# Rows of slots 10 and 11 loaded ahead of the remaining experts' weights in a macaron layer on one core

## Chip, cores and metric

The kernel runs on one core of a Trainium2 chip. The metric is device time in microseconds (us) of one execution, as the median of several. Lower is better.

## What is computed

The input is 4 sequences of 1024 tokens with 256 features, all in float32. A mixture-of-experts block is added to it with factor 0.5, then a recurrent attention layer, then the same mixture-of-experts block again:

```python
x = x + 0.5 * ffn(layernorm(x), w1, w2, router_w)
x = x + attn(layernorm(x), ...)
x = x + 0.5 * ffn(layernorm(x), w1, w2, router_w)

# ffn: 8 experts, 2 of them for each token, inner width 512
probs = softmax(x @ router_w.T)
topk_weights, selected = top_k(probs, 2)
for e in range(8):
    ew = sum(topk_weights * (selected == e))
    h = x @ w1[e].T
    out += ((h[:, 512:] * silu(h[:, :512])) @ w2[e].T) * ew
```

## The kernel before

`macaron` runs three stages one after the other: `ffn_first`, `attn` and `ffn_second`. Both mixture-of-experts stages use the same routine, `experts`, and the change touches what it is given by the two stages.

Routing writes a row for each pair of a token and one of its experts into a scratch table `xs` in device memory, sorted by expert. Each row is 260 float32 wide: 256 features and 4 numbers that say where the result belongs and with what weight. The table is then worked through in 71 **slots** of 128 rows, each slot with one expert. The order of the slots comes from a small table: first the full tiles of expert 0, then those of expert 1, and so on. In `ffn_second` this holds for the first 40 slots, made from the first three quarters of the tokens, which were routed during `attn`. The last quarter is routed beside the first slots, and the rest of the table follows.

Five engines work on each slot m. Each of them runs its own list of instructions in order:

- SyncE (SP, its queue is SPq) issues loads. `load` (L814 to L819) reads the number of the tile from the table (`value_load`, L818) and issues the DMA of 128 rows from `xs` (L819). For slots 12 and up it first waits until the transposes of slot m - 2 are done (L816) and until the weights of the rows of slot m - 2 were worked out (L817). Slots 0 to 9 have a buffer each (`ffn_ahead`, in `ffn_first` spent parts of `ffn_x`), slots 10 and up alternate between the two `ffn_tile` buffers. So the loads of slots 0 to 11 wait for nothing.
- TensorE (PE), in step m: `turn_rows` transposes slot m + 1 (L853), `up` multiplies slot m by the expert's two halves of w1 (L865, 16 matmuls each), `down` multiplies slot m - 1 by w2 (L875, 8 matmuls). During some steps it also does a part of the routing of the last quarter (L380, L397), in `ffn_second` in steps 7 to 11. `down` of slot m waits for `ffn_yout` of slot m - 1 (L873).
- ScalarE (ACT), in step m: copies the transposed rows out of PSUM (L940), SiLU (L946), then `fetch` copies the gate half of the next slot's w1 into a small buffer (L808). `fetch` waits until that expert's weights have landed.
- VectorE (DVE), in step m: the product of the halves (L991), `fetch` of the up half (L808), then `weigh` of slot m - 1 (L983, L985), which writes `ffn_place` and `ffn_yout`, then `meta` of slot m + 1 (L971 to L974), which works out the weights of the rows. `weigh` of slot m waits until the scatter of slot m - 2 has landed (L981).
- GpSimd (POOL): adds `ffn_yout` of slot m into the output rows with an indirect DMA (L1053). Each such scatter waits until the one before has landed in full (L1051).

The weights of an expert are 1 MB (w1t, L754) and 0.5 MB (w2t, L755). `Weights.load` waits, before each expert, until the one before it has landed.

In `ffn_first`, weights of experts 0 to 3 are loaded before the first rows. In `ffn_second`, only those of expert 0 are. What SyncE issues next is written out in the two functions `next_sync`. In `ffn_second` GpSimd starts only when the constants of the routing are there (`first_gpsimd`, L673); these are issued in `next_sync`, after rows of slots 2 to 9 and after the four loads of `ffn_x`.

Of the kernel before, what the change touches and what calls it, by code (L numbers as in the profile page):

```python
# [28 lines left out]
AHEAD = 10  # L29
# [33 lines left out]
def clear(nc, sems):  # L63

    nums = sorted(s.num for s in sems)
    starts = [n for i, n in enumerate(nums) if i == 0 or nums[i - 1] != n - 1]
    ends = [n for i, n in enumerate(nums) if i == len(nums) - 1 or nums[i + 1] != n + 1]
    runs = [range(a, b + 1) for a, b in zip(starts, ends)]
    with nc.Block() as block:

        @block.sync
        def _(sp):
            for x in runs[0::3]:
                sp.sem_clear(x)

        @block.scalar
        def _(act):
            for x in runs[1::3]:
                act.sem_clear(x)

        @block.vector
        def _(dve):
            for x in runs[2::3]:
                dve.sem_clear(x)
# [47 lines left out]
class Routing(Counting):  # L132
# [31 lines left out]
    @staticmethod  # L164
    def load(sp, lasting, cst, s_cst):
        for n in ("lower", "ones", "row", "part"):
            sp.dma_start(lasting[n][:, :], cst[n]).then_inc(s_cst, 16)  # L167
# [358 lines left out]
def ffn_first(nc, tag, x_in, x1, a, xs, pool_sems):  # L526

    with ExitStack() as ctx:
# [39 lines left out]
            sp.wait_ge(s_copy, 16 * BATCH * LEAD)  # L568

        def next_sync(sp, load):  # L570
            for m in range(2, AHEAD):
                load(m, m % 2)
            wts.load(sp, a, range(READY, EXPERTS))
            for m in range(AHEAD, AHEAD + 2):
                load(m, m % 2)

        def first_vector(dve):
            dve.wait_ge(s_cst, 16 * 6)
# [34 lines left out]
        def first_gpsimd(pool):  # L613
            pool.wait_ge(s_cst, 16 * 6)
            table.empty(pool, empty, lasting["part"][:, 0:1])
            for g in range(LEAD):
# [4 lines left out]
        spent = [t[:, :, :].rearrange("p i d -> p (i d)") for t in x[0:LEAD]]  # L621
        ahead = [spent[m % LEAD][:, m // LEAD * XW:(m // LEAD + 1) * XW] for m in range(AHEAD)]
        first = Front(first_sync, next_sync, first_vector, first_scalar, first_tensor, first_gpsimd)
        late = Late(r, CHOSEN, x[CHOSEN], s_x[CHOSEN], s_cst, 16 * 6, s_init, SPARE_TILES, empty, 16 * TOPK * GT * LEAD,
                    [LEAD, CHOSEN], Slots(None, None, 0, 1, 6, 8, 9, 13))
# [4 lines left out]
def ffn_second(nc, tag, a, table, x2, out, xs, pool_sems):  # L630

    with ExitStack() as ctx:
        sems = []

        def sb(name, shape, dt=F32):
            return ctx.enter_context(nc.sbuf_tensor(f"{tag}_{name}", shape, dt))

        def sem(name):
            sems.append(ctx.enter_context(nc.semaphore(f"{tag}_{name}")))
            return sems[-1]  # L640

        psum = [ctx.enter_context(nc.psum_tensor(f"{tag}_bank{i}", [P, 512], F32)) for i in range(8)]
        ident, rw, s_copy = sb("ident", [P, P]), sb("rw", [P, KCH, EXPERTS]), sem("copy")
        s_id, s_cst, s_x, s_init = sem("id"), sem("cst"), sem("x"), sem("init")
        x, empty = sb("x", [P, GT, DIM]), sb("empty", [P, XW])
        lasting = Routing.lasting(sb, a)
        table.room(sb, sem)
        r = Routing(table, lasting, sb, sem, (psum[0:2], [late_gate(psum)], [late_counts(psum)]), rw, ident,
                    [sb("rows", [P, GT, XW])], [sb("slot_u", [P, TOPK, GT], U32)])

        def first_sync(sp):
            wts.load(sp, a, range(1))
            sp.dma_start(ident[:, :], a["ident"]).then_inc(s_id, 16)

        def next_sync(sp, load):
            sp.wait_ge(wts.s, 32)
            for m in range(2, AHEAD):
                load(m, m % 2)
            for b in range(BATCH):
                sp.dma_start(x[:, 2 * b:2 * b + 2, :], token_rows(x2, b * SEQ + CHOSEN * PT, PT // P)).then_inc(s_x, 16)  # L660
            sp.dma_start(rw[:, :, :], a["rwt"]).then_inc(s_cst, 16)
            Routing.load(sp, lasting, a, s_cst)
            wts.load(sp, a, range(1, EXPERTS))
            for m in range(AHEAD, AHEAD + 2):
                load(m, m % 2)

        def first_scalar(act):
            act.preload_act_table_set("silu_and_others")

        def first_tensor(pe):  # L670
            pe.wait_ge(s_id, 16)

        def first_gpsimd(pool):  # L673
            pool.wait_ge(s_cst, 16 * 5)
            table.empty(pool, empty, lasting["part"][:, 0:1])
            pool.wait_ge(s_x, 16 * BATCH)

        def copy_out(sp):
            for g in range(GROUPS):
                rows = slice(g * TOKENS // GROUPS, (g + 1) * TOKENS // GROUPS)  # L680
                sp.dma_start(out[rows, :].rearrange("(p i) d -> p (i d)", p=P),
                             x2[rows, :].rearrange("(p i) d -> p (i d)", p=P)).then_inc(s_copy, 16)
            sp.wait_ge(s_copy, 16 * GROUPS)

        wts = Weights(sb, sem)
        first = Front(first_sync, next_sync, None, first_scalar, first_tensor, first_gpsimd)
        late = Late(r, 0, x, s_x, s_cst, 16 * 5, s_init, 0, empty, 16 * TOPK * GT * PASSES,
                    [0], Slots(2, 4, 6, 7, 12, 14, 15, 19))
        ahead = [sb(f"ahead{i}", [P, XW])[:, :] for i in range(AHEAD)]
        experts(nc, sb, sem, psum, a, ident, table, wts, xs, x2, pool_sems, first, late, ahead, copy_out)  # L690
        clear(nc, sems)


def late_gate(psum):
    return psum[7][:, 0:GT * EXPERTS]


def late_counts(psum):
    return psum[7][:, P:P + GT * EXPERTS], psum[7][:, 2 * P:2 * P + GT * EXPERTS]
# [58 lines left out]
def token_rows(t, first, count):  # L758

    return t[first:first + count * P, :].rearrange("(i p) d -> p i d", p=P)  # L760
# [1556 lines left out]
```

## Time and profile before

| | us |
|---|---|
| median of 3 runs | 2022.26 |
| lowest and highest run | 2020.98, 2032.61 |
| the profiled execution | 2036.49 |
| its span, first to last instruction | 2034.3 |

The profile is of one execution, and it took 14.2 us more than the median. Times inside it are microseconds from the start of its span. "Busy" counts an engine's own instructions; the stretch before an instruction in which its engine stood still is given in brackets, with what ended it. SPq rows are the issue of a DMA, not its transfer.

### The profile page before, as it was taken

What the parts mean: (1) busy time and instruction counts of PE and PEld (TensorE: products, weight loads), DVE (VectorE), ACT (ScalarE), POOL (GpSimd) and SP (SyncE); (2) the same over time, 40 slices, a digit from 0 to 9 for tenths busy, and PEclk for the clock granted to TensorE, in tenths of its full rate; (3) what the DMA queues carried; (4) which work ended last, traced back from release to release, by engine and by line L of the source; (5) the groups of instructions that cost most, each with busy time, mean ns of one, the idle gap of its engine ahead of it and who ended that gap; (6) DMA issues with size and microseconds to landing.
All of it is one profiled execution on the core that took longest, in us unless ns stands there. A gap on an engine that the chain in (4) does not pass through costs nothing. (4 is left out here: it accounts for less than half of the span.)

```text
span 2034.3 us, 68500 instructions
## 1 busy us (share of the span) xinstructions
PE 1535.9 (76%) x26124; PEld 1293.7 (64%) x26125; DVE 1168.8 (57%) x3491; ACT 782.2 (38%) x1805; POOL 751.1 (37%) x976
## 2 busy tenths in 40 slices
PE   4599999996656469555776736786557789999995
PEld 3499999995244355343653525544445679999994
DVE  6546444443277785667766596757767336444442
ACT  1243333331465234553335543356523233333331
POOL 2454322222083341661514625318334122622222
PEclk9999999998777698676787767877759889999997
DMA  9454333222101000010000001000100553433224
GB/s 295 164 158 87 71 50 49 47 47 43 41 9 46 27 16 21 7 49 22 21 21 4 24 29 37 21 6 10 44 6 16 186 168 48 89 70 50 47 47 109
DMA packets 86441, 116.95 MB, mean 57 GB/s; under 512 B 13832, under 2 KB 77008, under 8 KB 84176
## 3 DMA queue, kind: packets, MB, share of 16 engines
q1 hardware_dynamic: 58928, 77.14, 12.6%
q0 software_dynamic: 27360, 37.80, 10.5%
q8 instruction: 93, 1.52, 0.3%
q14 instruction: 60, 0.49, 0.1%
HBM read 64.88 MB, written 54.21 MB: 59 GB/s over the span
## 5 line engine op out<-in xcount | busy, mean ns | idle before, releaser
L1053 POOL DMA_INDIRECT x<-ffn_yout,ffn_place x142 | 222.2, 1565 | 525.8 <-DVE ffn_yout L985 462.4
L991 DVE TENSOR_TENSOR ffn_inner<-ffn_inner,ffn_bank 128x512 f32<-128x512 f32 x142 | 97.5, 686 | 355.7 <-PE ffn_bank L865 349.9
L865 PE MATMUL ffn_bank<-ffn_tileT,ffn_gate_now 128*128 128x128 f32 x2272 | 281.5, 278 | 0.0
L865 PE MATMUL ffn_bank<-ffn_tileT,ffn_up_now 128*128 128x128 f32 x2272 | 278.0, 276 | 0.0
L875 PE MATMUL ffn_bank<-ffn_w,ffn_inner 128*128 x1136 | 269.0, 380 | 1.7 <-DVE ffn_yout L985 1.7
L865 PEld LDWEIGHTS ffn_bank<-ffn_tileT,ffn_gate_now 128*128 128x128 f32 x2272 | 269.7, 195 | 0.1
L865 PEld LDWEIGHTS ffn_bank<-ffn_tileT,ffn_up_now 128*128 128x128 f32 x2272 | 266.4, 193 | 0.0
L946 ACT ACTIVATE ffn_inner<-ffn_bank 128x512 f32<-128x512 f32 x142 | 84.8, 597 | 470.2 <-PE ffn_bank L865 459.9
L875 PEld LDWEIGHTS ffn_bank<-ffn_w,ffn_inner 128*128 128x128 f32 x1136 | 205.0, 191 | 24.7 <-issue 2.7
L808 ACT COPY ffn_gate_now<-ffn_w 128x1024 f32 x142 | 148.4, 1045 | 31.0 <-issue 23.5
L808 DVE COPY ffn_up_now<-ffn_w 128x1024 f32 x142 | 98.8, 696 | 53.3 <-issue 42.2
L1766 PE MATMUL at_bank<-pass_right,pass_left 32*32 32x48 f32 x3072 | 55.7, 239 | 79.5 <-DVE pass_right L1636 53.7
L1766 PEld LDWEIGHTS at_bank<-pass_right,pass_left 32*32 32x32 f32 x3072 | 50.5, 134 | 95.7 <-issue 95.7
L414 POOL DMA_INDIRECT xs<-ffn_rows,ffn_slot_u x80 | 80.2, 1002 | 60.1 <-DVE ffn_slot_u L327 36.7
L414 POOL DMA_INDIRECT xs<-at_kept_rows,at_kept_slots x64 | 73.7, 1152 | 64.2 <-POOLq L1590 45.9
L2151 PE MATMUL at_bank<-pass_kq,at_S 32*32 32x48 f32 x3072 | 59.2, 229 | 30.0 <-DVE at_S L2238 20.7
L2151 PEld LDWEIGHTS at_bank<-pass_kq,at_S 32*32 32x32 f32 x3072 | 50.3, 123 | 39.8 <-issue 39.7
L2122 POOL TENSOR_TENSOR pass_kq<-at_qb,at_eg 128x128 f32 (+1 forms) x96 | 42.0, 456 | 84.7 <-DVE pass_Rt L2221 84.7
L2159 PE MATMUL at_wide<-pass_R,pass_tu 32*32 32x32 f32 x3072 | 49.3, 206 | 26.5 <-issue 12.8
L985 DVE TENSOR_SCALAR ffn_yout<-ffn_bank,ffn_weight 128x256 f32<-128x256 f32 x142 | 67.5, 476 | 0.2 <-issue 0.2
L2168 PE MATMUL at_bank<-pass_ar,pass_U 32*32 32x48 f32 x3072 | 60.8, 226 | 6.4 <-issue 3.0
L2159 PEld LDWEIGHTS at_wide<-pass_R,pass_tu 32*32 32x32 f32 x3072 | 40.6, 118 | 36.5 <-issue 35.8
(497 smaller groups left out, 3088.4 us busy)
## 6 DMA issues: line engine op xcount, KB each, us to landing
ffn_w<-in_w1t_dram SPq DMA_DIRECT2D x16, 1024.0 KB, 5.2
ffn_tile<-xs SPq DMA_DIRECT2D x122, 130.0 KB
ffn_w<-in_w2t_dram SPq DMA_DIRECT2D x16, 512.0 KB, 6.3
ffn_x<-in_x_dram SPq DMA_DIRECT2D x16, 256.0 KB, 4.6
x<-ffn_x SPq DMA_DIRECT2D x16, 256.0 KB, 5.9
pass_xa<-x SPq DMA_DIRECT2D x12, 256.0 KB, 3.2
pass_xr<-x SPq DMA_DIRECT2D x12, 256.0 KB, 2.7
x<-pass_xr SPq DMA_DIRECT2D x12, 256.0 KB, 2.1
```

The costliest lines, as they stand in the source:

```text
L414: pool.indirect_dma_start(xs, bass.IndirectOffsetOnAxis(ap=slot_u[:, c, i:i + 1], axis=0), rows[:, i, :], None).then_inc(s_scat, 16)
L808: copy(half_now[half][b][:, :, :], src.rearrange("p e k f -> p (e k) f")).then_inc(s_now[half], 1)
L865: t = pe.matmul(bank[:, i * P:(i + 1) * P], half_now[half][b][:, k, i * P:(i + 1) * P], rowsT[b][:, k * P:(k + 1) * P], start=(k == 0), st ...
L875: t = pe.matmul(p_y, inner[b][:, k * P:(k + 1) * P], w2[:, bass.ds(e * 1024 + k * DIM, DIM)], start=(k == 0), stop=(k == ICH - 1))
L946: act.activation(inner[b][:, :], p_g[b][:, :], ACT.Silu).then_inc(s_silu, 1)
L985: dve.tensor_scalar(yout[b][:, :], p_y, weight[b][:, 0:1], None, ALU.mult).then_inc(s_ys, 1)
L991: dve.tensor_tensor(inner[b][:, :], inner[b][:, :], p_u[b][:, :], ALU.mult).then_inc(s_act, 1)
L1053: pool.indirect_dma_start(total, bass.IndirectOffsetOnAxis(ap=place[b][:, 0:1], axis=0), yout[b][:, :], None, compute_op=ALU.add).then_inc ...
L1766: t = pe.matmul(bank[r, uu * 2 * RW:(uu + 1) * 2 * RW], lo[r, u0 + uu, :, :].rearrange("p l c -> p (l c)"), hi[r, u0 + uu, :, :].rearrange ...
L2151: tiles(lambda c, r: pe.matmul(b_p[f][r, c, 0:KQ], S[r, ch + c, :], kq[b][r, ch + c, :], start=(c == 0), stop=False, skip_group_check=True ...
L2159: tiles(lambda c, r: pe.matmul(b_u[f][r, c * HD:(c + 1) * HD], tu[b][r, ch + c, :], R[f][r, c, :], start=True, stop=True)).then_inc(s_u[f], 1)
L2168: tiles(lambda c, r: pe.matmul(b_p[f][r, c, SUB:RO], U[f][r, c, :], ar[b][r, ch + c, :], start=False, stop=(c == HC - 1), skip_group_check ...
```

## The change

Both `next_sync` functions issue the loads of slots 10 and 11 right behind those of slots 2 to 9. Before, they stood at the end, behind the weights of the experts that were still to come. No load is added or dropped, and no wait is changed.

```diff
@@ ffn_first
         def next_sync(sp, load):
-            for m in range(2, AHEAD):
+            for m in range(2, AHEAD + 2):
                 load(m, m % 2)
             wts.load(sp, a, range(READY, EXPERTS))
-            for m in range(AHEAD, AHEAD + 2):
-                load(m, m % 2)
@@ ffn_second
         def next_sync(sp, load):
             sp.wait_ge(wts.s, 32)
-            for m in range(2, AHEAD):
+            for m in range(2, AHEAD + 2):
                 load(m, m % 2)
             for b in range(BATCH):
                 sp.dma_start(x[:, 2 * b:2 * b + 2, :], token_rows(x2, b * SEQ + CHOSEN * PT, PT // P)).then_inc(s_x, 16)
             sp.dma_start(rw[:, :, :], a["rwt"]).then_inc(s_cst, 16)
             Routing.load(sp, lasting, a, s_cst)
             wts.load(sp, a, range(1, EXPERTS))
-            for m in range(AHEAD, AHEAD + 2):
-                load(m, m % 2)
```

AHEAD is 10, READY is 4, EXPERTS is 8.

## Rows read from the trace of the kernel before

**Rows 1.** The page, busy time of each engine over the span.
```profile
PE 1535.9 (76%) x26124; PEld 1293.7 (64%) x26125; DVE 1168.8 (57%) x3491; ACT 782.2 (38%) x1805; POOL 751.1 (37%) x976
```

**Rows 2.** Busy time by stretch; after the engines PEclk, DMA share, GB/s.
```profile
1660.00:1670.00 10.00, 10.00 (x58) 9.79 (x59) 2.57 (x8) 2.13 (x4) 1.68 (x2) 0.71 0.14 17
...
1652.00:1653.00 1.00, 0.00 (x0) 0.00 (x0) 0.00 (x0) 0.00 (x0) 0.00 (x0) 0.57 0.68 123
```

**Rows 3.** Waits from 1660 to the end: total us, times, longest.
```profile
PE ffn_bank L853 <- DMA ffn_tile<-xs: 9.4, 1, 9.4
```

**Rows 4.** Timeline of SyncE's queue in ffn_second: start, us, engine, line.
```profile
1591.98 13.05 SPq L819 DMA_DIRECT2D ffn_ahead<-xs  x10
...
1609.67 0.43 SPq L167 DMA_DIRECT2D ffn_part<-in_part_dram  x1
...
1653.00 0.33 SPq L754 DMA_DIRECT2D ffn_w<-in_w1t_dram  x1
...
1654.56 41.84 SPq L819 DMA_DIRECT2D ffn_tile<-xs  x7
```

**Rows 5.** The chain that ended last, in order of time, at those loads.
```profile
1610.62 6.75 DMA ffn_w<-in_w2t_dram
...
1653.85 0.27 SPq L818
1654.56 5.35 DMA ffn_tile<-xs
```

**Rows 6.** Timeline of TensorE, steps 8 to 11 of ffn_second.
```profile
1647.28 1.99 PE L875 MATMUL ffn_bank<-ffn_w,ffn_inner 128*128 x8
...
1649.91 0.64 PE L380 MATMUL ffn_bank<-ffn_ident,ffn_rows 128*128 128x128 f32 x4
1659.96 0.69 PE L853 MATMUL ffn_bank<-ffn_ident,ffn_tile 128*128 128x128 f32 x2 [9.41 <-DMA ffn_tile<-xs]
...
1666.57 1.89 PE L875 MATMUL ffn_bank<-ffn_w,ffn_inner 128*128 x8
...
1673.37 1.89 PE L875 MATMUL ffn_bank<-ffn_w,ffn_inner 128*128 x8
...
1676.38 0.38 PE L853 MATMUL ffn_bank<-ffn_ident,ffn_tile 128*128 128x128 f32 x2
...
1680.17 1.89 PE L875 MATMUL ffn_bank<-ffn_w,ffn_inner 128*128 x8
```

**Rows 7.** Timeline of GpSimd in ffn_second.
```profile
1613.48 0.31 POOL L438 MEMSET ffn_empty<- 128x260 f32 x1 [38.15 <-DMA ffn_part<-in_part_dram]
...
1614.70 1.79 POOL L1053 DMA_INDIRECT x<-ffn_yout,ffn_place  x1 [0.47 <-issue]
...
1638.61 1.55 POOL L1053 DMA_INDIRECT x<-ffn_yout,ffn_place  x1 [4.87 <-DVE ffn_yout L985]
1647.18 1.55 POOL L1053 DMA_INDIRECT x<-ffn_yout,ffn_place  x1 [7.03 <-DVE ffn_yout L985]
1654.49 1.55 POOL L1053 DMA_INDIRECT x<-ffn_yout,ffn_place  x1 [5.76 <-DVE ffn_yout L985]
1661.74 1.55 POOL L1053 DMA_INDIRECT x<-ffn_yout,ffn_place  x1 [5.71 <-issue]
```

**Rows 8.** Timeline of VectorE in step 7 of ffn_second.
```profile
1646.49 0.15 DVE L983 CAST ffn_place<-ffn_place_f 128x1 uint32<-128x1 f32 x1 [3.57 <-DMA x<-ffn_yout,ffn_place]
...
1647.33 0.22 DVE L974 SCALAR_TENSOR_TENSOR ffn_weight<-ffn_first,ffn_ahead 128x1 f32<-128x1 f32 x1
```

**Rows 9.** DMA issues from 1580 to 1700: count, KB each, median us to landing.
```profile
ffn_ahead<-xs SPq DMA_DIRECT2D x10, 130.0 KB, 2.1
```

**Rows 10.** Timeline of ScalarE, the gate copy for slot 5 of ffn_second.
```profile
1623.32 1.05 ACT L808 COPY ffn_gate_now<-ffn_w 128x1024 f32 x1
```

**Rows 11.** Timelines in ffn_first: load of slot 10, and its transposes.
```profile
121.28 52.88 SPq L819 DMA_DIRECT2D ffn_tile<-xs  x7
...
143.72 0.38 PE L853 MATMUL ffn_bank<-ffn_ident,ffn_tile 128*128 128x128 f32 x2
```

## Prediction

> **What bounds the kernel now.** I read the page first: TensorE is busy 76% of the span, more than any other engine [rows 1]. That is an average over three stages and says nothing of two loads, so I went to the places where those loads stand: SyncE's queue, then the waits, then the timelines of the engines around them.
>
> In `ffn_second` the order of issue is: ten loads of rows (slots 0 to 9), `ffn_x`, the constants, then the weights of experts 1 to 7, the last of them at 1653.00, and only then, at 1654.56, the load of slot 10 [rows 4]. TensorE had come to the transposes of slot 10 long before. Its last work of step 8 begins at 1649.91; the transposes start at 1659.96, after 9.41 us of standing still that the landing of `ffn_tile` ends [rows 6]. This is the only wait of its kind up to the end [rows 3], and the chain of waits shows it as a transfer of 5.35 us, issued behind the weights of expert 7 [rows 5]. The gap has a tail: the granted clock is 0.57 in the slice 1652 to 1653, the start of a fall to the half level (1.2 GHz), and 0.71 on average over the next 10 us of work [rows 2]. From the transposes to the next `down` takes 6.61 us there (1659.96 to 1666.57), against 3.79 at full clock (1676.38 to 1680.17) [rows 6]. The tail costs 6.61 - 3.79 = 2.82 us.
>
> In `ffn_first` the load of slot 10 is issued at 121.28 and its rows are transposed at 143.72 [rows 11]. It has 22 us of slack.
>
> A second chain lies just below TensorE's in `ffn_second`. GpSimd starts at 1613.48, when the last constant has landed, and its first scatter is at 1614.70 [rows 7]. Each scatter waits for the landing of the one before. At 1646.49 VectorE's `ffn_place` of slot 6 had waited 3.57 us for the landing of the scatter of slot 4 [rows 8]; TensorE's `down` of slot 7 starts 0.79 us behind it, at 1647.28 [rows 6]. So by step 8 the scatters already set TensorE's pace, barely.
>
> **The change part by part.**
>
> *ffn_first.* Two loads move ahead of the weights of experts 4 to 7. Nothing is saved, since the loads were hidden. The weights come later by two loads; priced by the slower loads of `ffn_second` that is at most 2.6 us. Counting the reference's own routing on its inputs, experts 0 to 3 have 3 + 3 + 4 + 4 = 14 full tiles here, so expert 4 is first needed by slot 14, four steps behind the transposes at 143.72 and over 20 us behind the last weight's issue, which lies before 121.28 [rows 11]. The cover is ample. Cost: 0.
>
> *ffn_second, removed.* The load of slot 10 is issued some 45 us earlier. Were nothing else to change, TensorE would go on where the wait began. In step 10 the transposes start 3.01 us after `down` (1673.37 to 1676.38) [rows 6]; behind `down` of slot 7 at 1647.28 that is 1650.3 instead of 1659.96, and with the tail the gain is 9.7 + 2.8 = 12.5 us. This is the upper bound of the gain.
>
> *ffn_second, added in front.* Ten loads take 13.05 us of SyncE's time [rows 4], 1.305 each, so everything behind slots 10 and 11 is issued 2.61 us later: `ffn_x`, the constants, and each expert's weights, as a chain in which each waits for the last. Two things hang on it.
>
> First, weights. Expert 1 lands at 1610.62 + 6.75 = 1617.37 [rows 5], so at 1619.98 after. By the same count of the routing, expert 0 has 5 full tiles among the first 40 slots (736 rows of the first three quarters), so slot 5 is the first of expert 1, and its copy on ScalarE is at 1623.32 [rows 10]. Slack 3.3 us; the later experts have more. Cost 0. If that cover were gone, the cost would be at most the delay itself, 2.6 us.
>
> Second, GpSimd. Its start moves from 1613.48 to 1616.09, the first scatter to 1617.31 [rows 7]. The scatters run one behind another through the whole stream of weights, and the stream shifts with them, so I shift the chain as a whole. The landing of a scatter is read from the start of the next less 0.69 us (1647.18 on GpSimd against 1646.49 on VectorE) [rows 7, 8]. That gives the landings of the scatters of slots 4, 5 and 6: 1646.49, 1653.80, 1661.05 before, 1649.10, 1656.41, 1663.66 after.
>
> Now TensorE step by step, with 0.79 from landing to `down`, 3.01 from `down` to the next transposes, and 3.79 from those to the next possible `down`:
>
> - `down` of slot 7: 1649.10 + 0.79 = 1649.9; transposes of slot 10, whose rows are there: 1652.9.
> - `down` of slot 8: 1656.7 by TensorE, 1656.41 + 0.79 = 1657.2 by the scatter. So 1657.2; transposes of slot 11: 1660.2.
> - `down` of slot 9: 1664.0 by TensorE, 1664.45 by the scatter. So 1664.45; transposes of slot 12: 1667.5 by TensorE.
> - The load of slot 12 waits for the weights of the rows of slot 10. They are ready 1.06 us after `ffn_place` (1646.49 to 1647.33 + 0.22 [rows 8]), so at 1663.66 + 1.06 = 1664.7. Then 0.71 us to issue (1653.85 to 1654.56 [rows 5]) and 2.1 us to land [rows 9], as the weights of expert 7 are through by then: 1667.5. Just in time.
> - `down` of slot 10: 1667.5 + 3.79 = 1671.3, where before it is 1680.17 [rows 6]. The scatter of slot 7 starts 0.69 behind the landing of 6, at 1664.35. Even with the 6.56 us that the scatter of slot 6 took to land (1654.49 to 1661.05) it would release `down` at 1671.7; without weights in the way I take it to be no bound. Both ends kept: 0 to 0.4.
>
> Sum: 1680.17 - 1671.3 = **8.9 us gained**. Seen from the bound: 12.5, less 2.6 for the late start of the scatters, less 1.0 of small further waits. Behind it both kernels run the same steps with everything resident, TensorE setting the pace, so the gain stays.
>
> The delay of GpSimd also shows earlier, through `weigh` in steps 3 to 6 and through the routing's work on ScalarE in step 5. Such a stall is at most 2.6 us, and it lies in time that TensorE later spends waiting for the scatter anyway. It could cost if the clock fell in it: one step of 6.61 instead of 3.79, of which the later waits take back most. I allow 1 us for it.
>
> One page bears on the size of the scatter. A landed scatter takes 6.56 us in this stream [rows 7]. By the Trainium skill, page "DMA: Bandwidth & Descriptors", section "Anatomy of one DMA — SWDGE (gpsimd) path", such a DMA takes about 2.0 us and bytes over 436 GB/s; for the 128 KB of `ffn_yout` that is an estimate of 2.3 us, and the sum would be the full 12.5 us. The trace disagrees here, with 6.56 us, so the sum goes by the trace.
>
> The profiled execution took 2036.49 us around its span of 2034.3; the median is 14.2 less. I subtract the gain from either: span 2025.4, median 2022.26 - 8.9 = **2013.4 us**.
>
> **The rivals.**
>
> *A: the full gain.* The scatters are no bound: they land faster once TensorE does not stand still, or the slow one of slot 4 does not come again (it took from 1638.61 to 1646.49 [rows 7, 8], 7.9 us against the 6.56 of slot 6). For it: the scatters are queued behind one another and not behind TensorE, and one slow transfer may be chance. Against it: VectorE visibly waits for one. Price: 2022.3 - 12.5 = 2009.8; with only slot 4's 1.3 us back, 2012.
>
> *B: the stall moves to slot 12.* Its load is issued while weights still stream and takes 5.35 us instead of 2.1, or the scatter of slot 6 lands late and holds back both `down` and this load. Then slot 12 is 3.3 us late, and if the clock falls, up to 2.8 more. Gain 8.9 - 3.3 = 5.6 to 2.8; time 2017 to 2019.5. Against it: the last weights are issued at 1653.00 + 2.6 and take some 6.4 us, so they are gone when that load is due at 1665.4.
>
> *C: no effect.* The wait is filled by another one of equal length, or the profiled stall is absent in the timed runs. Time 2022. Against it: I find no other wait near 9 us behind this one.
>
> *D: slower.* The scatters, started 2.6 us later and in closer competition with weights and the next loads of rows, take longer each. Six of them (slots 0 to 5) stand between 1617.3 and `down` of slot 8. Today that takes 1653.80 - 1614.70 = 39.1 us, 6.5 each. It decides from the point where `down` of slot 8 is no earlier than today's 1666.57, which is 8.1 us each; at 8.6 each the kernel is 3 us slower, 2025. Against it: the same stream runs beside them today. For it: that one took 7.9.
>
> **How the numbers follow.** The forecast, gain 8 to 10: 0.50. A, gain 10 to 12.5: 0.22. B: 0.16. C: 0.08. D: 0.04. The predicted time is that of the likeliest, 2013.4. The range leaves out C and D and the late end of B, and on the other side goes to the full gain with 1.5 us for the scatter of medians: 2008.3 to 2018.5. One per cent is 20.2 us, about what a measurement of this kernel can tell from no change. No case comes near it on the fast side, and D would need 11 us per scatter on the slow side. Faster by over 1%: 0.02. Within 1%: 0.96. Slower by over 1%: 0.02.
>
> **What would show it.** The load of slot 10 issued near 1605 and no wait of TensorE for `ffn_tile` there; clock 1.0 through 1650 to 1670; the first scatter near 1617.3; VectorE's `ffn_place` of slot 6 near 1649.1; transposes of slot 10 near 1653, `down` of slot 10 near 1671.3. In `ffn_first` nothing moves but the weights of experts 4 to 7. The prediction is wrong if the first scatter does not move, if the scatters' pace changes, or if slots 11 to 13 show a wait for their rows.

## The result

| | before | after |
|---|---|---|
| median of 20 runs each, us | 2027.56 | 2022.16 |
| lowest and highest | 2020.98, 2035.36 | 2015.15, 2030.67 |
| ratio after to before | | 0.9961, 95% interval 0.9949 to 0.9974 |
| span of the profiled execution | 2034.3 | 2013.0 |

The change gains 0.39% with an interval of 0.26 to 0.51%, that is 7.9 us (5.3 to 10.3) of 2027.56. The two medians lie 5.4 us apart, just inside that interval. The forecast was 8.9 us. The predicted time, 2013.4, and its range up to 2018.5 were too low all the same: they stood on a median of three runs, 2022.26, which twenty runs put at 2027.56.

The two spans differ by 21.3 us, and most of that is not the change; the execution profiled after is also the fastest of its twenty. I cut both executions at two issues of SyncE: the first load of attention and the first weights of `ffn_second`. From the timeline of SyncE's queue, before and then after:

```profile
505.41 1.93 SPq L1141 DMA_DIRECT2D begin_xa<-x  x4
...
1589.62 0.36 SPq L754 DMA_DIRECT2D ffn_w<-in_w1t_dram  x1
```

```profile
502.83 1.93 SPq L1137 DMA_DIRECT2D begin_xa<-x  x4
...
1574.32 0.36 SPq L750 DMA_DIRECT2D ffn_w<-in_w1t_dram  x1
...
1576.69 13.04 SPq L815 DMA_DIRECT2D ffn_ahead<-xs  x10
1590.50 1.99 SPq L815 DMA_DIRECT2D ffn_tile<-xs  x2
...
1596.48 0.43 SPq L167 DMA_DIRECT2D ffn_part<-in_part_dram  x1
...
1605.54 0.33 SPq L750 DMA_DIRECT2D ffn_w<-in_w1t_dram  x1
...
1612.99 0.33 SPq L750 DMA_DIRECT2D ffn_w<-in_w1t_dram  x1
...
1619.64 0.33 SPq L750 DMA_DIRECT2D ffn_w<-in_w1t_dram  x1
...
1626.20 0.33 SPq L750 DMA_DIRECT2D ffn_w<-in_w1t_dram  x1
...
1635.54 0.33 SPq L750 DMA_DIRECT2D ffn_w<-in_w1t_dram  x1
...
1642.35 0.33 SPq L750 DMA_DIRECT2D ffn_w<-in_w1t_dram  x1
...
1652.00 45.21 SPq L815 DMA_DIRECT2D ffn_tile<-xs  x9
```

(Lines behind the change are numbered 4 lower in the kernel after: L853 is L849 there, L865 is L861, and so on.)

`ffn_first` and what is before it took 505.4 and 502.8 us, which is not the change either, as second_only, with `ffn_first` as it was, has 502.7. Attention took 1084.2 and 1071.5, `ffn_second` 444.7 and 438.7. Attention, whose code is the same, makes 12.7 of the 21.3 us; in the ten later profiles it takes from 1075 to 1088 us in kernels that all leave it alone. So I read the change from `ffn_second` alone: 6.0 us in this pair. To lay the two side by side, 15.30 us is added to each time of after.

The rows of after that answer to [rows 6], TensorE in `ffn_second`:

```profile
1619.42 0.41 PE L849 MATMUL ffn_bank<-ffn_ident,ffn_ahead 128*128 128x128 f32 x2 [2.91 <-ACT ffn_tileT L936]
...
1639.67 0.38 PE L849 MATMUL ffn_bank<-ffn_ident,ffn_tile 128*128 128x128 f32 x2
...
1654.66 0.44 PE L849 MATMUL ffn_bank<-ffn_ident,ffn_tile 128*128 128x128 f32 x2 [0.71 <-DMA ffn_tile<-xs]
1658.51 1.89 PE L871 MATMUL ffn_bank<-ffn_w,ffn_inner 128*128 x8
```

The load of slot 10 is issued at 1590.50, 1605.8 laid beside before, and the 9.41 us before its transposes are gone (the second row). In their place stand a wait of 2.91 us before those of slot 7, which was not there before, and one of 0.71 us for the rows of slot 12. `down` of slot 10 starts at 1658.51, which is 1673.81 laid beside before; there it was 1680.17 [rows 6]. The forecast had 1671.3. Most of these 2.5 us are there at `down` of slot 7 already: 1636.56, or 1651.86 laid beside before, against 1649.9.

The wait of 2.91 us comes through ScalarE. Its reciprocal root for the routing (L331) waited for the moments (the mean and variance of each token's features), and SiLU of slot 5 stands behind it. Timeline of ScalarE, after:

```profile
1609.54 1.28 ACT L922 ACT_TABLE_LOAD   x1
1615.71 0.21 ACT L331 ACTIVATE ffn_rstd<-ffn_var 128x8 f32<-128x8 f32 x1 [4.88 <-DVE ffn_var L192]
...
1617.47 0.60 ACT L942 ACTIVATE ffn_inner<-ffn_bank 128x512 f32<-128x512 f32 x1
```

VectorE was late with the moments because it stood at `ffn_place` until a scatter had landed. Its timeline, then GpSimd's (which answers to [rows 7]):

```profile
1606.28 0.15 DVE L979 CAST ffn_place<-ffn_place_f 128x1 uint32<-128x1 f32 x1 [0.68 <-DMA x<-ffn_yout,ffn_place]
...
1613.72 0.15 DVE L979 CAST ffn_place<-ffn_place_f 128x1 uint32<-128x1 f32 x1 [2.71 <-DMA x<-ffn_yout,ffn_place]
...
1620.38 0.15 DVE L979 CAST ffn_place<-ffn_place_f 128x1 uint32<-128x1 f32 x1 [0.74 <-DMA x<-ffn_yout,ffn_place]
...
1626.99 0.15 DVE L979 CAST ffn_place<-ffn_place_f 128x1 uint32<-128x1 f32 x1 [0.29 <-DMA x<-ffn_yout,ffn_place]
...
1635.77 0.15 DVE L979 CAST ffn_place<-ffn_place_f 128x1 uint32<-128x1 f32 x1 [3.55 <-DMA x<-ffn_yout,ffn_place]
...
1643.08 0.15 DVE L979 CAST ffn_place<-ffn_place_f 128x1 uint32<-128x1 f32 x1 [4.28 <-issue]
```

```profile
1600.40 0.31 POOL L438 MEMSET ffn_empty<- 128x260 f32 x1 [40.38 <-DMA ffn_part<-in_part_dram]
...
1601.63 1.64 POOL L1049 DMA_INDIRECT x<-ffn_yout,ffn_place  x1 [0.47 <-issue]
```

Two things are to be seen here. GpSimd's first scatter is at 1601.63, or 1616.93 laid beside before, against a forecast of 1617.31. And each of VectorE's waits ends 0.2 to 0.8 us behind an issue of the next expert's weights on SyncE: 1606.28 behind 1605.54, 1613.72 behind 1612.99, 1620.38 behind 1619.64, 1626.99 behind 1626.20, 1635.77 behind 1635.54, 1643.08 behind 1642.35. SyncE issues at the moment the weights before have landed. So one scatter lands with the weights of each expert. The forecast had shifted the scatters as a chain with a pace of its own.

The trace of before shows the same, and the prediction did not read it there. `ffn_place` of slot 6 at 1646.49 [rows 8] and of slot 7 at 1653.79 stand 0.2 and 0.8 us behind the issues at 1646.25 and 1653.00 [rows 4]. SyncE's queue, then VectorE, before:

```profile
1646.25 0.33 SPq L754 DMA_DIRECT2D ffn_w<-in_w1t_dram  x1
```

```profile
1653.79 0.15 DVE L983 CAST ffn_place<-ffn_place_f 128x1 uint32<-128x1 f32 x1 [4.27 <-issue]
```

TensorE's clock fell behind this gap. Busy time by stretch (after the engines: PEclk, DMA share, GB/s):

```profile
1620.00:1622.00 2.00, 2.00 (x12) 2.00 (x11) 0.96 (x5) 0.00 (x0) 0.92 (x1) 0.53 0.73 160
```

The granted clock is 0.53, near the half level (1.2 GHz), after 2.91 us of standing still. From the first matmul of `up` to `down` this step takes 5.20 us (1619.66 to 1624.86) against 3.58 in the step before (1611.03 to 1614.61), so the clock cost 1.6 us more.

### The profile page after: what moved, and what is told of

It is laid out like the page before. It is cut to its first block and busy times, and to the rows that moved or that the text cites. A ratio compares the mean times of both kernels' runs of the same rounds, so it can differ in the third digit from the quotient of the medians.

```text
span 2013.0 us, 68500 instructions
## 1 busy us (share of the span) xinstructions
PE 1527.1 (76%) x26124; PEld 1286.0 (64%) x26125; DVE 1170.5 (58%) x3491; ACT 782.5 (39%) x1805; POOL 752.5 (37%) x976
## 5 line engine op out<-in xcount | busy, mean ns | idle before, releaser
L861 PE MATMUL ffn_bank<-ffn_tileT,ffn_gate_now 128*128 128x128 f32 x2272 | 281.2, 278 | 0.0
L861 PE MATMUL ffn_bank<-ffn_tileT,ffn_up_now 128*128 128x128 f32 x2272 | 278.1, 276 | 0.0
L861 PEld LDWEIGHTS ffn_bank<-ffn_tileT,ffn_gate_now 128*128 128x128 f32 x2272 | 269.3, 194 | 0.2
L861 PEld LDWEIGHTS ffn_bank<-ffn_tileT,ffn_up_now 128*128 128x128 f32 x2272 | 266.5, 193 | 0.0
L871 PEld LDWEIGHTS ffn_bank<-ffn_w,ffn_inner 128*128 128x128 f32 x1136 | 205.0, 190 | 25.1 <-issue 3.1
L804 ACT COPY ffn_gate_now<-ffn_w 128x1024 f32 x142 | 148.4, 1045 | 30.9 <-issue 23.5
L1982 PE MATMUL at_bank<-at_ident,pass_a_sb 128*128 128x128 f32 x72 | 16.8, 424 | 66.3 <-issue 51.4
```

The source lines that it names most:

```text
L804: copy(half_now[half][b][:, :, :], src.rearrange("p e k f -> p (e k) f")).then_inc(s_now[half], 1)
L861: t = pe.matmul(bank[:, i * P:(i + 1) * P], half_now[half][b][:, k, i * P:(i + 1) * P], rowsT[b][:, k * P:(k + 1) * P], start=(k == 0), st ...
L871: t = pe.matmul(p_y, inner[b][:, k * P:(k + 1) * P], w2[:, bass.ds(e * 1024 + k * DIM, DIM)], start=(k == 0), stop=(k == ICH - 1))
```

## The experiments

Their verdicts rest on `ffn_second`, from the issue of expert 0's weights to the end of the span, since attention alone moves by more than the effect. Each is one profiled execution, and four of them run the same `ffn_second` (changed kernel, after_again, after_third, second_only): they span 433.0 to 438.7 us. A difference smaller than that is not shown by one execution; what the experiments can show is the order and the times of single steps. Ratios are against the kernel before, in whole executions.

| kernel | ffn_second, us | ratio, 95% interval |
|---|---|---|
| before | 444.7 | |
| first_only | 442.2 | 1.0000, 0.9981 to 1.0019 |
| changed kernel | 438.7 | 0.9961, 0.9949 to 0.9974 |
| after_again | 434.4 | 0.9939, 0.9914 to 0.9963 |
| after_third | 433.0 | 0.9964, 0.9946 to 0.9983 |
| second_only | 434.2 | 0.9970, 0.9953 to 0.9987 |
| rows_behind_constants | 433.9 | 0.9954, 0.9933 to 0.9974 |
| constants_early | 433.8 | 0.9966, 0.9945 to 0.9986 |
| gpsimd_late | 440.0 | 0.9985, 0.9968 to 1.0003 |
| weights_spread | 434.0 | 0.9970, 0.9952 to 0.9989 |
| expert2_held | 433.0 | 0.9962, 0.9946 to 0.9978 |
| half_waits | 449.5 | 1.0022, 0.9999 to 1.0044 |

### Which stage gains

first_only has the two loads moved in `ffn_first` alone, second_only in `ffn_second` alone.

```diff
 # first_only, in ffn_second's next_sync (second_only: the same in ffn_first's)
-            for m in range(2, AHEAD + 2):
+            for m in range(2, AHEAD):
                 load(m, m % 2)
 ...
+            for m in range(AHEAD, AHEAD + 2):
+                load(m, m % 2)
```

> Only ffn_first has the two loads moved; ffn_second is as before. Theory (the loads of ffn_first were hidden): no change against the kernel before, within 1 us; ffn_second takes about 444.7 us again, with the 9.4 us wait for ffn_tile. Rival (part of the gain comes from ffn_first): 2 us or more faster, and the stretch from the first rows' issue to begin_xa shorter than the 420.7 us of before.

> Only ffn_second has the two loads moved. Theory: all of the gain, 6 to 9 us against the kernel before, with ffn_second at about 438.7 us as in the changed kernel. Rival (ffn_first has a share): 2 us or more less gain than the full change.

first_only is level with before, and TensorE waits in `ffn_second` again, 8.78 us of the 9.4 expected (its timeline):

```profile
1650.45 0.69 PE L851 MATMUL ffn_bank<-ffn_ident,ffn_tile 128*128 128x128 f32 x2 [8.78 <-DMA ffn_tile<-xs]
```

second_only has the gain, 6 us of the total by its ratio. Its `ffn_second` took 434.2 us and not the expected 438.7. The two loads of `ffn_first` bring nothing and cost nothing: from the first rows' issue to begin_xa it takes 420.7 us in before, 420.4 in first_only, and 420.9 both in second_only and in the changed kernel. first_only also shows the spread of `ffn_second` with the old order: 442.2 against 444.7 us. In the old order expert 5's weights took 9.1 us from issue to the next issue in the profile of before and 8.0 in this one.

### Is it the late start of GpSimd

rows_behind_constants moves only the two loads behind the constants; constants_early moves `ffn_x` and the constants ahead of the rows of slots 4 to 11.

```diff
 # rows_behind_constants
-            for m in range(2, AHEAD + 2):
+            for m in range(2, AHEAD):
                 load(m, m % 2)
 ...
             Routing.load(sp, lasting, a, s_cst)
+            for m in range(AHEAD, AHEAD + 2):
+                load(m, m % 2)
             wts.load(sp, a, range(1, EXPERTS))
 # constants_early
-            for m in range(2, AHEAD + 2):
+            for m in range(2, 4):
                 load(m, m % 2)
 ...
             Routing.load(sp, lasting, a, s_cst)
+            for m in range(4, AHEAD + 2):
+                load(m, m % 2)
             wts.load(sp, a, range(1, EXPERTS))
```

> As the changed kernel, but in ffn_second the loads of slots 10 and 11 stand behind ffn_x and the constants, still ahead of the weights of experts 1 to 7. GpSimd then starts as early as before; the weights stay 2.6 us late. Theory (the late start of the chain of scatters costs, by way of VectorE's wait in step 4 and ScalarE's reciprocal root in step 5): first scatter 2.6 us earlier than in the changed kernel, TensorE's wait before the transposes of slot 7 falls from 2.9 us to 1 us or less, and ffn_second takes 434.5 to 436.5 us, 2 to 4 us less than the 438.7 of the changed kernel. Rival (the late weights cost it, not the scatters): 438.7 us stays.

> As the changed kernel, but ffn_x and the constants of ffn_second are issued behind the rows of slots 2 and 3, ahead of those of slots 4 to 11. GpSimd can start about 8 us earlier than in the changed kernel, so its first scatter waits only for its data. Theory (the chain of scatters is the second bound): TensorE waits for no scatter and not for slot 12's rows, and ffn_second takes 432 to 433.5 us, the 12.5 us of the upper bound less at most 0.5; total 11 to 12.5 us faster than the kernel before. Rival (scatters are slower for another reason and bind at any start): 435 us or more, with VectorE's wait for the scatter of slot 4 still 3 us.

Both reached about 433.9 us, so the first expectation was missed by 0.6 us to the good and the second by 0.3 to the bad. Both lie within what the changed kernel itself does, 433.0 to 438.7, so the times alone decide nothing; constants_early gained 6.9 us in all by its ratio, not the 11 to 12.5 expected. The reason given for both fell. In constants_early GpSimd was ready at 1595.9, and this is what its scatters did (timeline of GpSimd, then of SyncE's queue):

```profile
1600.91 1.64 POOL L1051 DMA_INDIRECT x<-ffn_yout,ffn_place  x1 [5.04 <-issue]
1609.83 2.08 POOL L1051 DMA_INDIRECT x<-ffn_yout,ffn_place  x1 [7.28 <-DMA x<-ffn_yout,ffn_place]
1618.07 1.56 POOL L1051 DMA_INDIRECT x<-ffn_yout,ffn_place  x1 [6.16 <-DVE ffn_yout L983]
```

```profile
1608.84 0.33 SPq L752 DMA_DIRECT2D ffn_w<-in_w1t_dram  x1
...
1616.71 0.33 SPq L752 DMA_DIRECT2D ffn_w<-in_w1t_dram  x1
```

The first scatter starts 2.3 us earlier than in rows_behind_constants (21.4 us behind the start of `ffn_second` against 23.7), takes 8.9 us to the next, and that one 8.2. The third then starts 38.6 us behind the start of the stage, in rows_behind_constants 38.4. An earlier start is given back in full: the scatters wait for the weights of expert 1 and expert 2 to go through. The wait before the transposes of slot 7 is not gone, and in constants_early VectorE still waits up to 3.3 us for a scatter, as the rival had it. TensorE in rows_behind_constants, then in constants_early:

```profile
1622.93 0.41 PE L851 MATMUL ffn_bank<-ffn_ident,ffn_ahead 128*128 128x128 f32 x2 [1.21 <-ACT ffn_tileT L938]
```

```profile
1623.06 0.41 PE L851 MATMUL ffn_bank<-ffn_ident,ffn_ahead 128*128 128x128 f32 x2 [1.51 <-ACT ffn_tileT L938]
```

Laid beside the four executions of the changed `ffn_second`, this wait follows the end of expert 2's weights and not the start of GpSimd. Times are us from the issue of expert 0's weights:

| | GpSimd starts | expert 2's weights in | wait before slot 7 |
|---|---|---|---|
| after_again | 24.2 | 35.7 | none |
| after_third | 24.8 | 36.3 | 0.65 |
| rows_behind_constants | 22.5 | 37.0 | 1.21 |
| constants_early | 15.6 | 37.2 | 1.51 |
| second_only | 25.3 | 37.3 | 1.65 |
| changed kernel | 26.1 | 38.7 | 2.91 |

### One scatter for each expert's weights

gpsimd_late pushes the other way: GpSimd alone waits until expert 1's weights are in.

```diff
 # ffn_second, first_gpsimd
             pool.wait_ge(s_x, 16 * BATCH)
+            pool.wait_ge(wts.s, 64)
```

> As the changed kernel, but GpSimd in ffn_second also waits for expert 1's weights before its first scatter, so it starts about 5 us later. Theory (each scatter lands with the end of the weights of one expert, one scatter per expert): the first scatter lands with expert 2's weights instead of expert 1's, the whole chain is one expert later, 6.5 to 7.5 us, TensorE waits in steps 4 to 9 and ffn_second takes 440 to 446 us. Rival (scatters take some 6.5 us each from whenever they start): the chain is 5 us later, ffn_second 437 to 440 us. Second rival (scatters bound nothing): 434 to 438.7 us as in the changed kernel.

Timelines of SyncE's queue, VectorE and TensorE:

```profile
1624.43 0.33 SPq L751 DMA_DIRECT2D ffn_w<-in_w1t_dram  x1
```

```profile
1624.90 0.15 DVE L980 CAST ffn_place<-ffn_place_f 128x1 uint32<-128x1 f32 x1 [6.62 <-DMA x<-ffn_yout,ffn_place]
```

```profile
1625.69 3.36 PE L872 MATMUL ffn_bank<-ffn_w,ffn_inner 128*128 x8 [3.56 <-DVE ffn_yout L982]
```

The issue at 1624.43 is that of expert 3's weights, so expert 2's have just landed, and the first scatter lands 0.5 us behind them. It is one expert later than in the other kernels, as the theory has it. But it is also 6.5 us behind its start at 1618.42, which is what the rival says, and the 440.0 us lie at the lower edge of the theory's range and the upper edge of the rival's. The shift of the chain speaks for the theory: the first scatter starts 4.4 us later than in the mean of the four executions of the changed `ffn_second` (30.9 against 26.5 us into the stage), the third 6.5 us later (44.9 against 38.4). In these steps TensorE waits only twice, 3.56 us at this `down` and 2.53 before slot 7, and not in each of the steps 4 to 9. The rival that scatters take 6.5 us from any start falls with constants_early, where the first took 8.2, and with weights_spread below.

### Taking the stream away

weights_spread issues only experts 1 and 2 in one go and the others behind rows of later slots. half_waits (built on rows_behind_constants) keeps the order but never has more than one piece of an expert's weights in flight.

```diff
 # weights_spread, ffn_second (the loop of loads in experts then starts at slot 24)
-            wts.load(sp, a, range(1, EXPERTS))
+            wts.load(sp, a, range(1, 3))
+            for m in range(AHEAD + 2, 24):
+                load(m, m % 2)
+                if m % 2 == 0 and 12 <= m <= 20:
+                    wts.load(sp, a, [m // 2 - 3])
 # half_waits, Weights.load, from expert 1 of ffn_second on
             ...a["w1t"][e]).then_inc(self.s, 16)
+            if halves:
+                sp.wait_ge(self.s, 32 * e + 16)
```

> As the changed kernel, but in ffn_second only the weights of experts 1 and 2 are issued in one go; those of 3 to 7 follow behind the rows of slots 12, 14, 16, 18 and 20. Theory (the stream of weights is what makes scatters land late): from the third scatter to the one of slot 6 they land within 4.5 us of their start, not 5.7 to 7.9, and VectorE's ffn_place of slots 5 to 7 waits for none; TensorE is then held up later, since the rows of slots 13, 15, 17, 19 and 21 are queued behind 1.5 MB of weights: about 5.4 us to land, a wait of up to 3 us at each, so ffn_second takes 436 to 450 us. Rival (scatters are slow by themselves): 6.5 us each with no stream beside them.

> As the kernel with the rows of slots 10 and 11 behind the constants, but w2t of an expert is issued only when its w1t has landed, so there is never more than 1 MB in flight. Theory (a scatter lands when the weights issued ahead of it are through): scatters land behind each 1 MB or 0.5 MB piece, 3.5 to 5.5 us after their start, and TensorE's wait in step 6 is gone; but the stream takes 7 x 1.5 to 2 us more, ends near 62 us behind the first instead of 48, and the load of slot 12 lands 3 to 8 us late. ffn_second: 434 to 442 us. Rival (they need their 6.5 us whatever is in flight): scatters stay at 6.5 us and it gets slower by the same late rows.

The scatters of weights_spread from slot 2 on, timeline of GpSimd:

```profile
1624.79 1.56 POOL L1053 DMA_INDIRECT x<-ffn_yout,ffn_place  x1 [5.34 <-DVE ffn_yout L985]
1629.40 2.02 POOL L1053 DMA_INDIRECT x<-ffn_yout,ffn_place  x1 [3.05 <-issue]
1634.50 1.55 POOL L1053 DMA_INDIRECT x<-ffn_yout,ffn_place  x1 [3.08 <-DMA x<-ffn_yout,ffn_place]
1639.15 1.89 POOL L1053 DMA_INDIRECT x<-ffn_yout,ffn_place  x1 [3.10 <-DMA x<-ffn_yout,ffn_place]
1644.04 1.55 POOL L1053 DMA_INDIRECT x<-ffn_yout,ffn_place  x1 [3.00 <-DMA x<-ffn_yout,ffn_place]
1648.62 1.55 POOL L1053 DMA_INDIRECT x<-ffn_yout,ffn_place  x1 [3.02 <-DMA x<-ffn_yout,ffn_place]
```

With no weights beside them they follow each other every 4.6 to 5.1 us, so each lands in about 3.9 to 4.4. That is an estimate: it takes off the prediction's 0.69, which was read where VectorE stands between the landing and the next start. That is below TensorE's 5.5 us a step, and VectorE waits for none of them. The scatter is not slow by itself. The other half of the expectation was wrong: the rows of slot 13 and so on did not come late behind 1.5 MB of weights. Their load was due only one step later, at 1662.51 against the weights' issue at 1656.30, and landed in 2.2 us (the median of such loads there). TensorE waited 1.35 us before slot 7, behind a scatter that ran beside expert 2's weights. `ffn_second` took 434.0 us, better than expected and no better than the changed kernel.

In half_waits the scatters are 4.6 to 5.4 us apart in the middle of the stream, as the theory says. The second one is not: it starts at 1620.00 and lands 7.1 us later, long after the piece that was in flight at its start (through at 1621.84). TensorE's wait before slot 7 is 1.16 us, not gone. But an expert now takes 9.3 us, 2.5 more than in rows_behind_constants and not 1.5 to 2; the last one is issued 15.8 us later, and the wait before rows moves to slot 12 (TensorE):

```profile
1678.99 0.69 PE L853 MATMUL ffn_bank<-ffn_ident,ffn_tile 128*128 128x128 f32 x2 [14.05 <-DMA ffn_tile<-xs]
```

At 449.5 us its `ffn_second` is slower than that of before, and outside what was expected of it. The whole kernel can't be told from before: the interval of its ratio reaches down to 0.9999.

### What is left

expert2_held is weights_spread with the rows of slots 10 and 11 behind the constants and expert 2's weights held back, so that only the first scatter has a stream beside it. after_again and after_third are the changed kernel again.

```diff
             wts.load(sp, a, range(1, 2))
+            sp.wait_ge(r.s_stat, GT)
+            wts.load(sp, a, range(2, 3))
```

> ffn_x and constants stand ahead of the rows of slots 10 and 11, expert 1's weights follow, expert 2's are held until VectorE has taken the statistics in step 3, and those of 3 to 7 follow behind the rows of slots 12 to 20. So only the first scatter runs beside a stream. Theory (all that is left of the gain's shortfall is scatters that land with weights): TensorE waits less than 0.3 us before the transposes of slot 7 and less than 0.5 for the rows of slot 12, ffn_second takes 432 to 433.3 us, 1 to 2 us less than the best 433.8 to 434.4 so far. Rival (the rest is something else): 433.8 us or more. Against the kernel before 10 to 13 us faster.

> The changed kernel once more, for the spread of its own stages. ffn_second took 438.7 us in one execution of it and 434.2 us in one of the kernel with only ffn_second changed, which runs the same ffn_second. Theory (the 438.7 us held one slow transfer of weights that made TensorE wait 2.9 us and lose its clock): between 434 and 439 us, nearer 434 if no single expert's weights take over 7.5 us. Rival (the two differ by what is ahead of them): 438.7 us again with weights of 6.5 us each. Against the kernel before: 6 to 10 us faster.

> The changed kernel a third time, beside the one above on the same chip. ffn_second 434 to 435 us if each expert's weights take 6.2 to 7.3 us, up to 439 with a slow one; before the transposes of slot 7 TensorE waits 0.2 to 3 us, more the later the second scatter lands. Against the kernel before 6 to 11 us faster.

In expert2_held TensorE has no wait before slot 7 and none for slot 12's rows, and is busy throughout (busy time by stretch):

```profile
1640.00:1700.00 60.00, 60.00 (x470) 57.80 (x469) 30.89 (x99) 24.44 (x41) 15.00 (x9) 1.00 0.54 146
```

`ffn_second` takes 433.0 us there, within what was expected: 11.6 us less than in before, near the upper bound of 12.5. The total gains 0.38%, 7.7 us, less than the 10 to 13 I had expected of it, with an interval from 4.5 to 11. after_third reaches 433.0 as well, with a wait of 0.65 us before slot 7; after_again 434.4, with 1.00 us for the rows of slot 12. after_again gained 12 us by its ratio (7 to 17), after_third 7; 6 to 10 and 6 to 11 were expected. So the changed kernel spans 433.0 to 438.7 us, and what differs between its executions is how the weights of experts 1 and 2 and then 5 happen to go through. In its slowest profile expert 1's took 8.6 us from issue to the next issue (1596.96 to 1605.54), in after_third 6.9. Why one expert's 1.5 MB at times takes 1.5 to 3 us longer was not tried.

No version beats the changed kernel by more than its timing can tell: the ratios from 0.9939 to 0.9970 overlap.

## Where the prediction was right, and where it was not

Times in us from the issue of expert 0's weights, forecast and measured:

| | before | forecast | changed kernel | after_again | after_third | second_only |
|---|---|---|---|---|---|---|
| first scatter starts | 25.1 | 27.7 | 27.3 | 25.5 | 26.6 | 26.5 |
| `ffn_place` of slot 6 | 56.9 | 59.5 | 61.5 | 57.1 | 56.7 | 58.3 |
| transposes of slot 10 | 70.3 | 63.3 | 65.4 | 61.0 | 61.0 | 62.2 |
| transposes of slot 12 | 86.8 | 77.9 | 80.3 | 75.7 | 74.6 | 76.5 |
| `down` of slot 10 | 90.6 | 81.7 | 84.2 | 79.6 | 78.5 | 80.4 |

- **What bounded the kernel.** Right. The wait for slot 10's rows was real; the whole gain lies in `ffn_second`, none in `ffn_first`.
- **The upper bound, 12.5 us.** Right in size. The best profiles reach 11.6 us against the 444.7 of before.
- **The sum, 8.9 us.** Four profiles of the new order (438.7, 434.4, 433.0, 434.2) average 435.1 us, two of the old (444.7, 442.2) 443.5: 8.4 us. The timed gain is 7.9. The size was right, but for a reason that is only half true.
- **"The scatters run one behind another ..., so I shift the chain as a whole."** This step failed. I took the late constants to move the scatters by 2.61 us. They are tied to the end of each expert's weights: an earlier start gained nothing in constants_early, and in gpsimd_late a start 4.4 us later put the third scatter 6.5 us later. The term was too large as well. Against the mean of the two executions of the old order the first scatter came 0.4 to 2.2 us later, not 2.61, and the first weights behind the constants 1.1 to 1.9. The forecast came near in part by luck: the two loads delay the constants and the weights alike, and the weights' own spread, which it did not have, falls on both sides of it. In the profiled execution `ffn_place` of slot 6 came at 1635.77, or 1651.07 laid beside before, against 1649.10 forecast; in after_again at 1641.20, or 1646.67.
- **"Such a stall is at most 2.6 us ... I allow 1 us."** Mis-sized. It measured 2.91 us in the profiled execution and TensorE's clock fell with it; in after_again it is gone, in others 0.65 to 1.65 us. The 438.7 us lie 4.3 to 5.7 above the other three, and 3.2 to 4.4 of it is there at `down` of slot 7 (62.2 us into the stage against 59.1, 58.0 and 57.8). Two things bring `down` there within 0.2 us of each other: TensorE's own path, with the stall and 1.6 us of slower clock and no wait behind them, and the scatter of slot 4, which lands with the slow weights of expert 5 (1626.20 to 1635.54). They lie over each other and do not add up; what either would cost alone no run shows.
- **Slot 12's rows "just in time".** Off by little: 0.71 us late, 1.00 in after_again, 0.58 in second_only, not at all in after_third. This is a small form of rival B, and one of the signs that the prediction named for being wrong.
- **The weights of expert 1, cost 0.** No wait of TensorE for them shows.
- **The predicted time and its range.** This failed, and it is why 2022.16 lies outside 2008.3 to 2018.5. The term is the median before: 2022.26 of three runs, with 1.5 us allowed for the scatter of medians. Twenty runs gave 2027.56, and later sets of the same kernel 2025.06, 2031.73 and 2028.48. Three runs from 2020.98 to 2032.61 should have given 5 us or more each way. Less 8.9, the median of twenty would have led to 2018.7; of the 3.5 us that are left to 2022.16, 1.0 is the gain (7.9 by the ratio) and 2.5 the difference between that ratio and the two medians, 5.4 us apart.
- **The rivals.** A's gain, 10 us or more, came in the best executions (433.0 and 434.4 against 444.7; against the 442.2 of first_only it is 9.2 and 7.8), though the scatters land with the weights there too: at 6.6 to 7.3 us for an expert (after_again) TensorE's own steps nearly cover it. The page "DMA: Bandwidth & Descriptors" of the Trainium skill, section "Anatomy of one DMA — SWDGE (gpsimd) path", led to an estimate of 2.3 us for a scatter; the trace disagrees even without a stream, with about 3.9 us or more. C and D did not happen; gpsimd_late shows what D would have needed, and even that was not slower than before.

## What to carry to other kernels

Before a small load stands behind a long chain of weights, ask when its consumer comes; here weights that came 1 to 2 us later bought off a wait of 9.4. What is moved ahead also pushes back everything behind it, so look there for what another engine waits for: here the end of each expert's weights, with which the scatters landed, while for the later constants no run shows a cost. And for a gain of 8 us in 2000, read the stage that was changed in several executions: here a stage whose code was the same moved by 16 us.

## What was not expected of the hardware

The profile page's list of DMA queues, after, has two queues that carry data. Between 1575 and 1700 us q0 moved 2.23 MB, which is 17 scatters of 128 KB; so GpSimd's DMAs are not on SyncE's queue:

```profile
q1 hardware_dynamic: 58928, 77.14, 12.6%
q0 software_dynamic: 27360, 37.80, 10.6%
```

Yet a scatter of 128 KB (q0) that is issued beside 1.5 MB of weights (q1) lands when the weights do, most often 5.6 to 8 us later, and in about 3.9 to 4.4 us when nothing is beside it. By the Trainium skill, page "DMA: Bandwidth & Descriptors", section "Queues, rings and completion order", each DMA engine takes turns between the queues at packet granularity. From that alone I would expect the smaller transfer to be through well before the larger. The landings disagree. What holds a scatter back until then, its reads, its writes or its order among the packets, no run here separates.
